# Dense-layer weights asked for during the value projections, output weights after them

**Profile.** The page is one execution under the profiler, slowest core; times in us unless marked ns, Lnnn a source line. Parts: engine busy times, 40 slices in busy tenths (PEclk is TensorE's granted clock), DMA queues, the critical chain, the costliest instruction groups (busy, mean ns, idle before and its releaser), DMA issues.

```text
span 2602.7 us, 34081 instructions; the slowest of 8 cores (2550.8 to 2602.7 us)
## 1 busy us (share of the span) xinstructions
PE 2122.8 (82%) x11172; PEld 1054.4 (41%) x11172; DVE 794.1 (31%) x1215; ACT 779.1 (30%) x883; POOL 442.3 (17%) x715
## 2 busy tenths in 40 slices
PE   6979979899472884677778999999999999999761
PEld 6735435344121331233343444444444544444320
DVE  4422213101324064688540211212034222300213
ACT  3215302121012464577433122222212531212020
POOL 3113100003406100000120111111011310000515
PEclk7689989999776897899798999999989999999895
DMA  9999885999997279998329367484436885778997
GB/s 229 178 177 261 177 203 165 183 300 184 306 329 244 60 117 115 122 118 122 65 49 185 90 109 167 89 166 102 113 114 231 245 266 173 231 236 293 288 361 231
DMA packets 158912, 481.21 MB, mean 185 GB/s; under 512 B 15424, under 2 KB 37712, under 8 KB 143840
## 3 DMA queue, kind: packets, MB, share of 16 engines
q0 software_dynamic: 52880, 266.68, 51.4%
q1 hardware_dynamic: 105872, 212.37, 24.6%
HBM read 483.40 MB, written 176.16 MB: 253 GB/s over the span
## 4 chain that ended last, share of the span: by engine, by line
PE 57%; DMA 22%; DVE 7%; issue 5%; ACT 3%; another core or an unknown queue 3%; POOL 2%; SPq 0%; DVEq 0%; POOLq 0%; ACTq 0%
PE PS L385 17%; PE PS L534 9%; PE PS L522 8%; DMA xps<-xq 7%; PE PS L319 7%; PE PK L265 3%; PE PS L341 3%; DMA st<-hss 3%; DMA os<-ob 3%; PE PS L406 2%; DMA xg<-xns,smap 2%; DMA sbs<-wsh 2%; DMA xq<-x 2%; DVE bst L565 1%
## 5 line engine op out<-in xcount | busy, mean ns | idle before, releaser
L385 PE MATMUL PS<-whole,st 128*128 x1872 | 452.6, 402 | 132.7 <-DMA st<-hss 91.9
L385 PEld LDWEIGHTS PS<-whole,st 128*128 128x128 bf16 x1872 | 190.1, 102 | 378.8 <-issue 198.6
L522 PE MATMUL PS<-yT,mw 128*128 128x512 bf16 x1024 | 233.7, 392 | 5.3 <-DMA mw<-w 4.1
L534 PE MATMUL PS<-mw,hM 128*128 128x512 bf16 x1024 | 237.9, 396 | 0.0
L319 PE MATMUL PS<-yT,ws 128*128 128x512 bf16 x1024 | 227.6, 383 | 2.7 <-DVE ct L650 2.7
L341 PE MATMUL PS<-ws,hT 128*128 128x512 bf16 x1024 | 223.6, 380 | 0.1
L967 ACT COPY ob<-PS 128x1024 f32<-128x1024 f32 x80 | 79.3, 992 | 444.4 <-PE PS L385 320.9
L421 PE MATMUL PK<-yT,wqk 128*128 128x512 bf16 x512 | 129.8, 399 | 34.4 <-DMA wqk<-wqk 33.7
L522 PEld LDWEIGHTS PS<-yT,mw 128*128 128x128 bf16 x1024 | 103.2, 101 | 133.6 <-issue 21.2
L385 PE MATMUL PS<-whole,xp 128*128 x624 | 155.2, 393 | 1.8 <-issue 0.6
L565 DVE BATCH_NORM_STATS2 bst<-PS 128x6 f32<-128x512 f32 x64 | 41.4, 689 | 377.4 <-PE PS L489 377.4
(11 more groups left out here) (158 smaller groups left out, 2362.9 us busy)
## 6 DMA issues: line engine op xcount, KB each, us to landing
st<-hss SPq DMA_DIRECT2D x76, 512.0 KB, 7.6
os<-ob SPq DMA_DIRECT2D x76, 512.0 KB, 6.5
whole<-wexp POOLq DMA_DIRECT2D x32, 1024.0 KB, 35.7
mw<-w POOLq DMA_DIRECT2D x32, 1024.0 KB, 15.9
wbs<-wexp POOLq DMA_DIRECT2D x32, 1024.0 KB, 19.3
whole<-wbs POOLq DMA_DIRECT2D x32, 1024.0 KB, 16.6
xss<-xp SPq DMA_DIRECT2D x38, 512.0 KB, 5.7
hss<-hq SPq DMA_DIRECT2D x76, 256.0 KB, 3.9
```

Source lines behind the costliest of these rows:

```text
L385: mm = pe.matmul(ps[:, hs(half)], src[:, half, cs(kk)], whole[:, bass.ds(v - wa, 1024)].bitcast(BF16), start=(kk == 0), stop=(kk == 7))
L522: mm = pe.matmul(ps[:, hs(half)], mw1[g // 2 % 4][:, kk, cs(2 * (g % 2) + half)], yT[:, kk, ts(t)], start=(kk == 0), stop=(kk == 7))
L534: pe.matmul(ps[:, hs(half)], hM[:, fc, cs(q)], mw2[fc // 8][:, fc % 8, hs(half)], start=(fc == 0), stop=False)
```

**Timings so far.**

| | us |
|---|---|
| median of 3 runs | 2604.67 (2597.12 to 2717.38) |
| profiled execution, its own time | 2604.71 |
| its span, slowest core (core 3) | 2602.7 |
| spans of all cores | 2550.8 to 2602.7 |
| PE busy | 2122.8 (82%) |
| DVE busy | 794.1 (31%) |
| ACT busy | 779.1 (30%) |
| POOL busy | 442.3 (17%) |

**Task.**

```python
def _L0_attn_ref(x, proj, w_qkv, w_out, b_out, gamma, beta, w1, b1, w2, b2):
    residual = x
    q, k, v = jnp.split(x @ w_qkv.T, 3, axis=-1)      # then to 16 heads of 64
    q_f = jax.nn.elu(jnp.einsum('bhnd,hdf->bhnf', q, proj)) + 1.0
    k_f = jax.nn.elu(jnp.einsum('bhnd,hdf->bhnf', k, proj)) + 1.0
    kv = jnp.einsum('bhnf,bhnd->bhfd', k_f, v)
    attn = jnp.einsum('bhnf,bhfd->bhnd', q_f, kv)
    z = 1.0 / (jnp.einsum('bhnf,bhf->bhn', q_f, jnp.sum(k_f, axis=2)) + EPS_ATTN)
    attn = (attn * z[..., None]).transpose(0, 2, 1, 3).reshape(b, n, d)
    x = _layernorm(residual + attn @ w_out.T + b_out, gamma, beta)
    h = jax.nn.gelu(x @ w1.T + b1, approximate=False)
    return _layernorm(x + h @ w2.T + b2, gamma, beta)

x = x + 0.5 * _L0_ffn_ref(_layernorm(x), ...)
x = x + _L0_attn_ref(_layernorm(x), ...)
x = x + 0.5 * _L0_ffn_ref(_layernorm(x), ...)
```

**Modification.** In GpSimd's program the wait for the last value matmul and the load of the output weights move from before the first four `mw1` tiles (1 MB each as bf16) and the first `mw2` tile (2 MB) to behind them.

```diff
         g.dma_start(out=gam[:], in_=d_gb).then_inc(*up("gam_in", 0, 16))
-        g.wait_ge(*at("v_mm", 15))
-        g.dma_start(out=wout[:], in_=k1024(d_wout)).then_inc(*up("wout_in", 0, 16))
         for c in range(4):
             mlp_1(c)
         mlp_2(0)
+        g.wait_ge(*at("v_mm", 15))
+        g.dma_start(out=wout[:], in_=k1024(d_wout)).then_inc(*up("wout_in", 0, 16))
         for i in range(1, 8):
             g.wait_ge(*at("f_mm", (4 * i - 1, 3 if i > 1 else 1)))
             if i < 7:
                 pair_k(i + 1)
```

**Predicted.** The prediction took the kernel as bound, where the change acts, by transfers TensorE waits for: 10 + 22 + 4 = 36 us saved, perhaps 2 or 3 more from the clock, giving 2567 us, range 2550 to 2588.

**After the run.** Change in run time: -0.84%.

| | before | after |
|---|---|---|
| median of 6 runs each, us | 2605.6 | 2582.94 (2576.67 to 2586.49) |
| ratio to before | | 0.9916, 95% interval 0.9898 to 0.9934 |
| profiled execution, its own time, us | 2604.71 | 2576.77 |
| its span, slowest core, us | 2602.7 (core 3) | 2574.8 (core 7) |
| spans of all cores, us | 2550.8 to 2602.7 | 2519.2 to 2574.8 |

The ratio of 0.9916 is some 22 us of 2605.6 (17 to 27 by the interval). Of every kernel, before and after alike, some executions ran at a lower granted clock on part of the cores and took longer (of before, one of these six took 2717.4 us); ratios and intervals leave them out. The stages are read as the time between the first matmuls of one stage and the next on each core (L421 opens the heads, L489 the output projection, L522 the dense layer; the expert layer runs from the last L534 to the end of the span).

What follows compares the result with a forecast made beforehand.

Steps and rivals of the forecast that it cites:

- the window is free: Last value projections: 6.3 MB starts at about 895.5 instead of 925 us, while DMA is idle, without slowing them.
- the waits and their path: Head pairs: of TensorE's 10.0 us pbd and 33.7 us wqk waits, 36 us go, all on the path.
- the shift of the queue: Heads: everything queued behind the 6.3 MB comes about 29 us sooner; wqk lands near 1016 instead of 1048 us.
- the sum: Heads: 10 us from pbd, 22 from the long wqk wait and 4 from the second make 36 us.
- the term of 22 us: Long wqk wait in the heads: TensorE wants the tile at about 1009 us, some 7 of 28.9 stay, 22 go.
- the 4.8 us of the second wqk wait: Heads, second wqk tile: its 4.8 us wait mostly goes too, counted as 4 us.
- 2 or 3 us to the clock: Stretch of the long wait: granted clock, 0.64 against 1.00 before it, may give 2 or 3 us more.
- The way to a slower kernel that the prediction feared: Dense layers: clock at 0.95 of present costs 25 us; with delayed small operands, near 2625 us; slower by over 2%: 0.03.

**Why the prediction was right in kind and too large in size.**

**The cause.** The change moves the request for 6.3 MB of dense-layer weights from behind the last value matmul to 29 us ahead of it, where the DMA engines had been busy 0.00 of the time. During the next stage, the eight head pairs (the heads stage), TensorE waits for small weight tiles, pbd and wqk, that GpSimd asks for on the same queue, behind large transfers: these loads, and copies that narrow weights of the second expert layer from f32 to bf16 in HBM. On core 3 the first of these copies lands 27 us sooner, and TensorE's waits for those tiles fall from 37.5 to 12.0 us in the mean of the cores. The heads stage falls from 339.4 to 312.7 us, and the kernel from 2605.6 to 2582.9 us. With only the order changed and the start left late, the stage took 339.6 us: nothing came from the order. With only 2.1 MB started early it took 326.9 us: the gain follows the bytes.

**Right: the window is free.** The prediction said that the value projections would not slow. TensorE was busy 26.00 of 26.00 us at clock 1.00 while 170 GB/s ran beside it on core 3.

**Right: the waits and their path.** It named the pbd wait (10.0 us on core 3) and the long wqk wait (28.9 us) as lying on the path. The first went altogether. In the mean of the cores the heads stage less its waits is 300 to 302 us in all six kernels measured, with 5.0 to 37.5 us of waits, so every microsecond of such a wait is a microsecond of the stage.

**Too large: the shift of the queue.** It put the first narrowing copy 30 us sooner and the wqk tile 32 us sooner, with 7 of 28.9 us of the wait left, so that 22 go. On core 3, counted from the start of the heads, they came 27.1 and 27.2 us sooner, TensorE wanted the tile 10.7 us sooner (10 predicted), and 12.5 us were left. The tile took 40.8 us from request to use as it had before (40.9), not the 39 that the sum had. So the term of 22 us was 16.4. The times in the trace look nearer, copy at 975 and tile asked for at 977 as predicted, but the heads began 2.9 us sooner in that execution (921.1 us against 924.0), and 2.4 of these lie ahead of the first instruction that the change moves.

**Wrong: the 4.8 us of the second wqk wait "mostly go too".** They stayed, 6.2 us on core 3 and 4.5 to 6.2 on all cores. The tile is asked for when GpSimd's narrowing copies let it go, 19.5 us after TensorE resumes from the first wait (19.3 before), lands 23.0 us later (22.0), and is wanted 36.3 us after the resumption (36.5). Everything on both sides had moved together: the microseconds that the first waits give back bring TensorE to the second wait as much sooner as the tile comes. The four cores that reach the heads ahead of their neighbours say it too: their first wait, 23 to 27 us, went altogether, and the second stayed, 4.5 to 5.5 us where it had been 5.6 to 7.7. With the output weights loaded only behind the last small tile, the long wait was down to 1 us on the four later cores and the second still 8 us; it was 0 to 2.0 us on the four ahead.

**The sum.** On core 3 the waits gave 10.0 + 16.4 - 1.4 = 25.0 us where the prediction had 10 + 22 + 4 = 36. The rest of its 28.3 us in the stage, 3.3, lies outside the waits. The prediction had put 2 or 3 us to the clock, and the granted clock over the stage did rise from 0.88 to 0.93 on this core, but in the mean of the cores the stage less its waits gained only 1.2 us. The mean stage gained 26.7 us and the profiled executions differ by 27.9; that of the changed kernel, 2576.8 us, is at the fast end of its six, whose median is 22.7 us below before. The way to a slower kernel that the prediction feared, a granted clock 5% lower in the dense layer at a cost of 25 us, did not come: the dense layer took 556.4 us against 557.4.

**What the sum had not looked at: the other cores.** It was made from one core. In each pair of neighbours (0 and 1, 2 and 3, and so on) one core reached the heads ahead of the other, and waited less. Before, the four that were behind lost 43 to 45 us to these waits and the four ahead 29 to 35; after, 19 to 20 and 4.5 to 5.5. The first narrowing copy, which stands behind all the loads, let GpSimd go 66 to 69 us after the start of the heads on the four ahead and 80 to 82 us on the four behind, before the change. One reason shows in what a core moves in the first 10 us windows of its loads, core 1 (ahead) and then its neighbour core 0 of the changed kernel:

```profile
880.00:890.00 10.00, 10.00 (x48) 4.53 (x47) 0.00 (x0) 3.08 (x3) 0.00 (x0) 1.00 1.02 214
890.00:900.00 10.00, 10.00 (x48) 4.54 (x47) 0.00 (x0) 3.07 (x3) 0.00 (x0) 1.00 1.09 193
900.00:910.00 10.00, 8.03 (x38) 3.35 (x36) 3.35 (x5) 5.41 (x7) 0.53 (x1) 1.00 0.97 165
```

```profile
880.00:890.00 10.00, 5.15 (x42) 3.05 (x42) 0.00 (x0) 7.86 (x8) 1.76 (x4) 0.85 0.00 0
890.00:900.00 10.00, 9.78 (x38) 4.14 (x38) 0.00 (x0) 3.38 (x4) 3.65 (x7) 0.81 0.96 146
900.00:910.00 10.00, 9.95 (x47) 4.58 (x47) 0.00 (x0) 2.76 (x3) 0.00 (x0) 1.00 1.02 176
```

Core 1 moves 214 GB/s while core 0 is silent, and 165 once both load. Before the change it was the same with the roles exchanged: from 915 to 925 us core 0 moved 214 and core 1 nothing, from 935 to 945 they moved 170 and 162. The core ahead has some of its loads done at the higher rate; that this is the whole of the difference was not shown. The loads are counted by the bf16 bytes that they write (1024 KB for a tile whose f32 source is 2048 KB). If they read twice what they write, 214 written is 428 read, and 165 to 176 written is 330 to 352 read. The Trainium skill, "HBM Reference", section "Specifications (TRN2)", says that the two cores of a memory domain share its bandwidth, with about 425 GB/s for one that streams alone and about 358 for each when both do. This trace comes near both: 428, and 330 to 352, which is 2 to 8% under the page's figure.

**What to carry to other kernels.**

Large loads whose data are wanted much later belong in a stretch where the DMA engines are idle, ahead of the wait that happens to stand before them, if their own memory is already free. Left late, they were paid for here by the small tiles asked for next: 37.5 us of waits against 12.0. What matters for a small tile is the bytes ahead of it in its queue: moving the load of the output weights into the middle of the heads stage only moved the wait (312.9 us for the stage, as with the change alone), and moving it behind the last small tile removed it (304.8 us). When two waits follow each other on one queue, count the shift of the queue once instead of adding up the waits: here 27 us of shift gave 25.0 us of waits on core 3, where adding them up had given 36.

**What the runs showed of the hardware that was not expected.**

A core's share of the memory depends on when its neighbour loads: in the changed kernel, core 1 wrote 214 GB/s alone and 165 while core 0 wrote 176 beside it, in loads that turn f32 into bf16. The core of a pair that started the heads 9 to 23 us behind its neighbour had a heads stage 10 to 17 us longer, before (345.4 to 349.4 against 329.2 to 335.1 us) and after (318.9 to 322.1 against 304.0 to 305.3).
